# Routing of a mixture of experts: most tiles routed before the last images are done, and the slot table from one chain of products

**Profile.** One profiled execution on the slowest core, in us unless ns is written; L12 is line 12 of the kernel. 1 busy time (PEld: TensorE's weight loads), 2 busy tenths in 40 slices (PEclk: granted clock), 3 DMA queues, 4 the chain that ended last, 5 costly groups with the idle time before them and its releaser, 6 DMA issues.

```text
span 1077.6 us, 24425 instructions
## 1 busy us (share of the span) xinstructions
PE 953.4 (88%) x7603; PEld 691.5 (64%) x7604; DVE 700.3 (65%) x1816; ACT 498.9 (46%) x1017; POOL 521.3 (48%) x612
## 2 busy tenths in 40 slices
PE   6989999999999999998773239999999999999994
PEld 5767555555555555555442228888888888888883
DVE  6987667777788878888736825464546464645462
ACT  3668655666666666766651113232322222222220
POOL 6011002456555555555564334555555555565643
PEclk9989988888899989999875559999999999999997
DMA  8001112333333323333344023343434423444430
GB/s 252 4 2 50 41 41 73 97 100 89 91 98 94 97 78 93 101 101 111 95 129 61 0 49 64 71 71 72 70 65 71 73 58 64 73 73 72 72 54 5
DMA packets 118305, 80.22 MB, mean 74 GB/s; under 512 B 64576, under 2 KB 110944, under 8 KB 118112
## 3 DMA queue, kind: packets, MB, share of 16 engines
q1 hardware_dynamic: 96656, 53.88, 18.2%
q0 software_dynamic: 20240, 24.77, 14.3%
q10 hardware_dynamic: 1344, 0.74, 0.3%
HBM read 35.00 MB, written 22.84 MB: 54 GB/s over the span
## 4 chain that ended last, share of the span: by engine, by line
PE 73%; DVE 15%; issue 5%; ACT 2%; DMA 2%; POOL 1%; SPq 1%; POOLq 0%; DVEq 0%; ACTq 0%
PE acc L2177 20%; PE big L2167 18%; PE big L1865 6%; PE acc L1924 5%; DVE work L1349 4%; PE py L1858 4%; PE py L1836 3%; PE py L1936 2%; PE acc L1836 2%; PE px L1806 2%; DVE work L1233 2%; PE px L1814 1%; PE px L1798 1%; PE big L1752 1%; PE big L1759 1%
## 5 line engine op out<-in xcount | busy, mean ns | idle before, releaser
L1130 ACT ACTIVATE work<-big,work 128x256 f32<-128x256 f32 x312 | 122.1, 476 | 286.1 <-DVE work L1637 264.9
L2167 PE MATMUL big<-work,expert_w 128*128 128x256 f16 x1872 | 212.6, 274 | 12.6 <-DMA work<-work 12.1
L2177 PE MATMUL acc<-expert_w,work 128*128 x1872 | 213.6, 274 | 10.1 <-DVE work L1637 8.6
L1349 DVE TENSOR_REDUCE work<-big 128x4 f32<-128x1024 f32 x128 | 155.7, 1216 | 82.5 <-PE big L1865 82.4
L2177 PEld LDWEIGHTS acc<-expert_w,work 128*128 128x128 f16 x1872 | 180.8, 98 | 42.4 <-issue 20.0
L2167 PEld LDWEIGHTS big<-work,expert_w 128*128 x1872 | 183.9, 98 | 35.2 <-issue 13.2
L728 POOL DMA_INDIRECT out<-work,sidx x78 | 142.8, 1831 | 48.5 <-POOL sidx L725 33.6
L1657 DVE SCALAR_TENSOR_TENSOR work<-acc,work 128x256 f32<-128x256 f32 x78 | 34.2, 480 | 182.8 <-PE acc L2177 182.8
L1865 PE MATMUL big<-work 64*128 64x256 f16 x1024 | 105.6, 293 | 17.6 <-DVE work L1349 12.7
L719 POOL DMA_INDIRECT work<-m_rows,gidx x78 | 78.7, 1008 | 44.9 <-POOL gidx L716 33.0
L1637 DVE TENSOR_TENSOR work<-work 128x1024 bf16<-128x1024 f32 x78 | 95.6, 1225 | 2.7
(11 more groups left out here) (317 smaller groups left out, 1550.6 us busy)
## 6 DMA issues: line engine op xcount, KB each, us to landing
work<-in_L_ffn_W SPq DMA_DIRECT2D x64, 256.0 KB, 2.9
work<-expert_w SPq DMA_DIRECT2D x96, 128.0 KB, 2.1
out<-expert_w SPq DMA_DIRECT2D x16, 256.0 KB, 2.2
out<-expert_w POOLq DMA_DIRECT2D x16, 256.0 KB, 4.8
m_rows<-work SPq DMA_DIRECT2D x16, 256.0 KB, 2.8
expert_w<-in_x SPq DMA_DIRECT2D x3, 1024.0 KB, 17.2
work<-m_rows,gidx POOLq DMA_INDIRECT x78, 2.8
work<-work SPq DMA_TRANSPOSE x78
```

Source lines behind the costliest of these rows:

```text
L1130: last = s.activation(hf[:, f, :], big[:, half, k * TT:(k + 1) * TT], ACT.Gelu_apprx_tanh, bias=b1e[:, bass.ds(e * FC + f, 1)], scale=1.0 ...
L1349: v.tensor_reduce(mx[:, :, :, u].rearrange("p c r -> p r c"), big[:, 0, :].rearrange("p (r c k) -> p r c k", r=2, c=NS), AX.X, ALU.max, ne ...
L2167: last = t_.matmul(dst, w[:, bass.ds(e * (NC * F) + (c * F + f * P), P)], x[:, c, :], start=(n == 0 and c == 0), stop=(n == 2 and c == NC ...
L2177: last = t_.matmul(acc[:, 2 * t, :], x[:, f, t * P:(t + 1) * P], w[:, bass.ds(e * (FC * D) + f * D, D)], start=(f == 0 and n == 0), stop=( ...
```

**Old kernel.**

| what | us |
|---|---|
| time, median of 3 runs (lowest, highest) | 1078.91 (1073.04, 1079.08) |
| the profiled execution's own time, and its span | 1079.45, 1077.6 |
| VectorE busy, 540 to 560 / 560 to 580 / 580 to 600 / 600 to 620 | 6.52 / 8.41 / 16.45 / 17.20 |
| GpSimd busy in the same four stretches | 16.48 / 11.55 / 0.47 / 9.52 |
| TensorE's granted clock in the same four stretches | 0.84 / 0.59 / 0.50 / 0.50 |
| VectorE idle before 548.27, 560.98, 566.86 | 5.78, 7.89, 3.87 |
| the six low halves of the last weights (L1509) on VectorE, from 568.80 | 3.69 |
| first product of the experts' stage | at 638.38 |

**Reference program.**

```python
xt = m.reshape(-1, Dd)                       # 4096 tokens, 256 wide
probs = jax.nn.softmax(xt @ Wg, axis=-1)     # 8 experts
wts, idx = jax.lax.top_k(probs, K)           # K = 2
wts = wts / jnp.sum(wts, axis=-1, keepdims=True)
h1 = jax.nn.gelu(jnp.einsum('td,edf->etf', xt, W1) + b1[:, None, :])
ye = jnp.einsum('etf,efd->etd', h1, W2) + b2[:, None, :]
sel = ye[idx, jnp.arange(T)[:, None], :]
moe_out = jnp.sum(wts[..., None] * sel, axis=1)
```

**Patch.** The routing is cut in two. `early_masks` chooses the experts of the first 26 tiles (images 0 to 12) on VectorE inside round 15; TensorE sums their masks at the start of round 16, and VectorE makes their ranks, positions and coded rows around the last context and the last residual. Behind the last logits stand the six tiles left. The position is kept without the expert's first slot; that is a multiple of 256, so it is added to the high part alone (`offs`). The loop is gone: a coded row is a one-hot of the low seven bits times the token's number, stored as the half-float whose bits are 2048 + token (+ 4096 for the second choice), so that one product with the plain column one-hot carries the whole number. 64 such products add up in `py`, whose bits are read back. Of the six low halves of the last weights that stood ahead of the routing, two stand behind the gates and four behind the slot indices. New buffers lie in areas of the first stage that are no longer read.

```diff
+        def early_masks():
+            dve.wait_ge(r_pool, 3)
+            v.tensor_copy(iota_f, iota_i)
+            rstep(v.tensor_copy(code_u, code_i))
+            v.tensor_copy(code, code_u.bitcast(F16))
...
+            logit_read.wait(dve, NA // 2 - 1, 1)
+            choose_two(0, NA)
...
+        def code_rows(lo, hi):
+            for n in range(lo, hi):
+                v.tensor_scalar(coded[:, n, :], iota_h, posb[:, n:n + 1], code[:, n:n + 1], ALU.is_equal, ALU.mult).then_inc(coded_ready, 1)
...
+        early_sums = column_sums(0, NA, 1)
+        ranks(0, NA, early_sums)
+        rstep(v.tensor_copy(early, early_sums[:, NA - 1, :]))
+        context(B - 1, 1)
+        positions(0, NA)
+        code_rows(0, 12)
+        residual(B - 1)
+        residual_stats(B - 1)
+        code_rows(12, 2 * NA)
...
+        choose_two(NA, NTL)
         rstep(v.tensor_tensor(mx2, mx2, mx1, ALU.subtract))
...
+        last_low(2)
+        last_low(3)
+        late_ = column_sums(NA, NTL, 2)
...
+        ranks(NA, NTL, late_)
+        positions(NA, NTL)
+        rstep(v.tensor_tensor(spread_base.rearrange("p (n e) -> p n e", e=E), masks.rearrange("p (n e) -> p n e", e=E),
+                              firsts.unsqueeze(1).broadcast_to([P, 2 * NTL, E]), ALU.mult))
+        rstep(v.tensor_reduce(offs, spread_base.rearrange("p (n e) -> p n e", e=E), AX.X, ALU.add))
...
+        def columns_hot(g):
+            v.tensor_tensor(col_hot[g], iota_h[:, 0:NCOL].unsqueeze(1).broadcast_to([P, HB, NCOL]),
+                            posa[:, g * HB:(g + 1) * HB].unsqueeze(2).broadcast_to([P, HB, NCOL]), ALU.is_equal).then_inc(hot_ready, 1)
+
+        for g in range(5):
+            columns_hot(g)
+        code_rows(2 * NA, 2 * NTL)
+        for g in range(5, 8):
+            columns_hot(g)
...
+        dve.wait_ge(r_pe, 3)
...
+        for k in (0, 1, 4, 5):
+            last_low(k)
...
+            if i == B:
+                pe.wait_ge(tri_ready, 1)
+                negmT_ready.wait(pe, B - 1, 1)
+                pe.wait_ge(r_dve, ROUTE_EARLY)
+                route_sums(0, NA)
...
+        pe.wait_ge(r_dve, ROUTE_MASKS - 1)
+        route_sums(NA, NTL)
...
+        for n in range(2 * NTL):
+            if n % HB == 0:
+                pe.wait_ge(hot_ready, n // HB + 1)
+            if n == 2 * NA:
+                pe.wait_ge(coded_ready, 2 * NTL)
+            last = t_.matmul(py[:, 0:NCOL], coded[:, n, :], col_hot[n // HB][:, n % HB, :], start=(n == 0), stop=(n == 2 * NTL - 1))
```

More of the change, by code:

```diff
@@ L40 @@
 NCOL = NSLOT // P
+NTL = 2 * B
+NA = 2 * (B - 3)
 EPS = 1e-5
@@ L191, in build @@
     iota_i = wk(P).bitcast(I32)
[L192 to L195, removed]
+    code_i = wk(2 * NTL).bitcast(I32)
+    code_u = wk(NTL).bitcast(U16)
+    wk(112)
     at_fixed = at[0]
@@ L208, in build @@
     qst, kst = ([v3(t.bitcast(F16), 8) for t in stack_] for stack_ in (qst_f, kst_f))
+    stacks_at, vext_at = at[0] - 6144, at[0]
     vext = wk(1024).rearrange("p (c h e) -> p c h e", c=NS, h=H)
@@ L257, in build, with taker, take @@
     b1e = wk(E * FC)
-    rt = lambda n: wk(n)
-    NTL = 2 * B
     te3 = lambda t: t.rearrange("p (t e) -> p t e", e=E)
-    mask1, mask2, cmask, cand, lrest, ra, rb_, rank = (rt(NTL * E) for _ in range(8))
-    mx1, mx2, pick = rt(NTL), rt(NTL), rt(NTL)
     wts = sb("wts", [P, NTL, 2])
-    pos = rt(2 * NTL)
+    def taker(area, lo, hi):
+        free = [lo]
+        def take(n):
+            free[0] += n
+            assert free[0] <= hi, (free[0], hi)
+            return area[:, free[0] - n:free[0]]
+        return take
@@ new lines, in build @@
+    rt = taker(mats, 0, 1024)
+    masks = rt(2 * NTL * E)
+    mask1, mask2 = masks[:, 0:NTL * E], masks[:, NTL * E:]
+    spread_base = rt(2 * NTL * E)
+    cand, lrest = spread_base[:, 0:NTL * E], spread_base[:, NTL * E:]
+    tcmp = spread_base[:, 0:NT * E]
+    tok, emp, dest = (mask1[:, n * NCOL:(n + 1) * NCOL] for n in range(3))
+    slot16 = mask2[:, 0:NCOL // 2]
+    rt = taker(mats, 1024, 1536)
+    pos, offs = rt(2 * NTL), rt(2 * NTL)
+    lower = rt(E * E).rearrange("p (e j) -> p e j", e=E)
@@ L265, in build @@
     pos_i, posa_i, posb_i = (rt(2 * NTL).bitcast(I32) for _ in range(3))
     posa, posb = rt(2 * NTL), rt(2 * NTL)
[L267 to L270, removed]
+    rt = taker(mats, 2048, 2560)
     iota_f = rt(P)
     iota_h = rt(P // 2).bitcast(F16)
-    iota_p = rt(1)
-    jstep = rt(16)
-    slot_f = rt(NCOL)
-    HB = 8
-    hotb = rt(HB * P).bitcast(F16).rearrange("p (u n b) -> p u n b", u=2, n=HB)
-    hot1 = rt(HB * NCOL).bitcast(F16).rearrange("p (u n a) -> p u n a", u=2, n=HB)
@@ L280, in build @@
[L280 to L283, removed]
+    jstep, tef, code = rt(16), rt(NT), rt(2 * NTL)
+    mx1, mx2, pick = rt(NTL), rt(NTL), rt(NTL)
+    ntile, tbase, tend, firsts, early = (rt(E) for _ in range(5))
+    rt = taker(work, stacks_at + 2048, stacks_at + 3072)
+    cmask, rank = rt(NTL * E), rt(NTL * E)
+    HB = 8
+    hot_of = lambda t: t.bitcast(F16).rearrange("p (n a) -> p n a", n=HB)
@@ L284, in build @@
+    col_hot = [rt(HB * NCOL // 2)]
+    cmp = rt(E * 16)
+    rt = taker(work, stacks_at + 64, stacks_at + 1024)
+    col_hot += [rt(HB * NCOL // 2) for _ in range(3)]
+    rt = taker(work, stacks_at + 3072, stacks_at + 4096)
+    col_hot += [rt(HB * NCOL // 2) for _ in range(3)]
+    rt = taker(mats, 1536, 2048)
+    col_hot += [rt(HB * NCOL // 2)]
+    col_hot = [hot_of(t) for t in col_hot]
+    coded = work[:, vext_at:vext_at + NTL * P].bitcast(F16).rearrange("p (n b) -> p n b", b=P)
     tex = sb("tex", [1, NT], I32)
@@ L287, in build @@
     assert at[0] <= at_c, (at[0], at_c)
+    rt = lambda n: wk(n)
     at[0] = at_fixed + E * D + E * FC
@@ L300, in build @@
     ys = v3(wk(512), 2)
-    ident_bf = sb("ident_bf", [P, P], BF16)
     img = lambda d: d.rearrange("(i t p) d -> i p t d", t=NS, p=P)
@@ L361, in build @@
     tri_ready = sem("tri_ready")
-    ROUTE_RANKS = 45
     img_done_act, img_done_pe = sem("img_done_act"), sem("img_done_pe")
     r_dve, r_pool, r_act, r_pe, r_ld = sem("r_dve"), sem("r_pool"), sem("r_act"), sem("r_pe"), sem("r_ld")
-    hot_ready, hot_cols = Count(sem("hot_ready"), 2), Count(sem("hot_cols"), 2)
-    hot_rows, hot_used = Count(sem("hot_rows"), 2), Count(sem("hot_used"), 2)
+    hot_ready, coded_ready = sem("hot_ready"), sem("coded_ready")
     route_done = sem("route_done")
@@ L377, in build @@
     gates_in, gate_chain, bias_ready = sem("gates_in"), Count(sem("gate_chain"), 1), Count(sem("bias_ready"), 1)
-    ROUTE_GATES = 18
-    ROUTE_MASKS = 15
+    ROUTE_EARLY, ROUTE_MASKS, ROUTE_GATES = 14, 44, 47
     def expert(eng, j):
@@ L568, in _ @@
         g.iota(iota_i, pattern=[[1, P]], base=0, channel_multiplier=0).then_inc(r_pool, 1)
-        g.iota(iota_pi, pattern=[[0, 1]], base=0, channel_multiplier=1).then_inc(r_pool, 1)
-        g.iota(slot_i, pattern=[[P, NCOL]], base=2 * T + P, channel_multiplier=1).then_inc(r_pool, 1)
-        g.memset(zero16, 0.0).then_inc(r_pool, 1)
+        g.iota(code_i[:, 0:2 * NA].rearrange("p (k t) -> p k t", k=2), pattern=[[T, 2], [P, NA]], base=2048, channel_multiplier=1).then_inc(r_pool, 1)
+        g.iota(code_i[:, 2 * NA:].rearrange("p (k t) -> p k t", k=2), pattern=[[T, 2], [P, NTL - NA]], base=2048 + P * NA,
+               channel_multiplier=1).then_inc(r_pool, 1)
         pool.wait_ge(const_pool, 5)
@@ L704, in _ @@
         pool.wait_ge(img_done_act, 1)
-        for c in (src_ready, dst_ready, hot_cols):
+        for c in (src_ready, dst_ready):
             c.open(pool)
[L707 to L711, removed]
         def gather(j, u):
@@ L1115, in _ @@
         s.activation(wts[:, :, 1], mx2, ACT.Exp).then_inc(r_act, 1)
[L1116 to L1120, removed]
         act.wait_ge(route_done, 1)
@@ L1409, in image_round @@
                 context(c1, 1)
+            if i == B - 1:
+                early_masks()
             if is_image(n1):
@@ L1509, in last_low @@
             v.scalar_tensor_tensor(lo[:, part_], last_raw[k], WS, hi[:, part_], ALU.mult, ALU.subtract).then_inc(last_lo, 1)
[L1511 to L1523, removed]
         rsteps = [0]
@@ L1529, in rstep @@
             dve.wait_ge(r_dve, rsteps[0])
[L1531 to L1551, removed]
@@ L1552, in _, with choose @@
-        choose(te3(lrest), mx2, mask2)
+        tiles = lambda t, lo, hi: te3(t)[:, lo:hi]
+        def choose(lo, hi, l, mx_, mask):
+            n = hi - lo
+            row = lambda t: t[:, lo:hi].unsqueeze(2).broadcast_to([P, n, E])
+            experts = iota_f[:, 0:E].unsqueeze(1).broadcast_to([P, n, E])
+            cand_ = tiles(cand, lo, hi)
+            rstep(v.tensor_reduce(mx_[:, lo:hi], l, AX.X, ALU.max))
+            rstep(v.tensor_tensor(cand_, l, row(mx_), ALU.is_lt))
+            rstep(v.scalar_tensor_tensor(cand_, cand_, 16.0, experts, ALU.mult, ALU.add))
+            rstep(v.tensor_reduce(pick[:, lo:hi], cand_, AX.X, ALU.min))
```

(108 more changed lines are left out.)

**After the run.** The edit saved 1.2% of the run time.

The changed kernel takes 1066.63 us (median of 10 runs, 1059.61 to 1073.90) against 1078.87 (10 runs, 1073.04 to 1082.55): a ratio of 0.9882, with an interval of 0.9860 to 0.9904. It is 12.2 us faster, where 22 were forecast. One figure above has to be mended: the slot table has 78 x 128 entries, two columns for each expert tile of 256 rows, and not 39 x 128.

What follows compares the result with a forecast made beforehand. The chain of waits from the last logits to the slot indices, 49.5 us, was taken as the bound; 26.3 us would remain, saving 23.2 less 1.5 for delays, about 22: 1057 us, between 1049 and 1065.

Steps and rivals of the forecast that it cites:

- The late routing: Routing left behind the last image's logits, up to the slot indices: forecast 26.3 us in place of 49.5.
- TensorE's 64 products: In the late routing: 9.7 us at 0.15 us each, with VectorE making their operands faster than that.
- the short steps ahead of them: Late routing ahead of the 64 products, from choosing for six tiles to the first column one-hot: 14.2 us.
- the indices: Last piece of the late routing, behind the 64 products: 2.4 us.
- The choice of 26 tiles: Early choice on VectorE: about 12 steps of 0.38 us and some copies, 5.7 us, inside its 5.78 us wait before 548.27.
- The sums: Sums for the 26 early tiles: said to fit the 7.89 us in which VectorE waited before 560.98.
- A delay of 1.5 us ahead of the last residual: Positions and twelve coded rows, about 4 us, just fill 3.87 us before the last residual; 1.5 us charged for delays.
- The coded rows: Early rows: twelve counted with the positions, about 4 us together; all 52 priced only in the slower case, 61 us.
- the forecast's case for a slower kernel: Coded rows share GpSimd's busy stretch at 1.18 us each: a loss of 24 us, 1103 us; slower by over 1% 0.03.
- The low halves behind the slot indices: Four low halves of the last weights, moved behind the slot indices: said to run during the gather's latency.

**Why the prediction held in direction and missed in size.**

The main cause first. The kernel became 12.2 us faster because the routing behind the last logits shrank from 49.4 to 24.3 us; it did not become 22 us faster because the early routing needs 37.3 us of VectorE, beside 27.0 that were free, and pushes the last logits and the late routing back. It needs so much because GpSimd works beside it and holds VectorE's steps up: by the shortest durations that the traces show for these steps it would be about 24 us, less than was free (an estimate: the constants 1.1, the choice 4.9, the sums 3.9, the positions 2.4, and 11.7 for 52 rows at 0.22 to 0.23 each). The 37.3 is VectorE's busy time from the last but one context to the first late choice (42.31 and 5.53 us) less the 10.54 of the run in which nothing was routed early. The stretch up to the first late choice grew from 38.5 to 49.4 us; to the 37.7 of that run it is 11.7 more.

- **The late routing (forecast 26.3 us, measured 24.3): near, though by two misses.** The forecast let TensorE's 64 products set the end, at 0.15 us each, the time of a product with 156 columns. With 78 columns they took 5.6 us in all, 0.087 each, and VectorE set the end: 8.5 us for one-hots and rows, and 1.6 for the table of the tiles' experts, which had no term of its own. The two nearly cancel; the 2 us are mostly the short steps ahead of them and the indices, each a little shorter than forecast.
- **The choice of 26 tiles in 5.7 us, into a gap of 5.78: wrong, it took 9.3** with its constants. The forecast put undisturbed durations into time in which VectorE was idle, and left out that GpSimd was busy in it. A two-input step of 0.37 us became 0.66 to 1.32 and ended when GpSimd's instruction did. The sums, forecast to fit into 7.89 us, took 9.4, and the last context started five us after TensorE had its products ready, 5.2 later than before, counted from the second half of the context ahead of it. This is the step that failed.
- **A delay of 1.5 us ahead of the last residual, for positions and twelve rows: near, it was 1.2** (7.1 us from the last context to the residual in place of 5.9). By the same count the last logits came 5.5 us later than before: the 5.2 of the choice and the sums and these 1.2, less 0.9 that the way from the residual to the logits was shorter.
- **The coded rows: 40 of the 52 early ones had no term in the sum.** They stood only in the forecast's case for a slower kernel, at 1.18 us each. Undisturbed, rows follow each other at about 0.23 us (12 in 2.76), beside GpSimd at 0.37 on average (40 in 14.79). That put the first late choice 5.5 us behind the last logits. At 0.23 us the 40 would have taken 9.2 us (an estimate), just the time from their start to the last logits (583.16 to 592.34): leaving them out of the sum failed by the same cause, GpSimd's work beside them. So the forecast's case for a slower kernel had the right mechanism, at three times the price that was measured.
- **The low halves behind the slot indices are not quite free.** GpSimd's first copy of indices took 0.58 us in place of 0.18 beside them, and the way to the experts' first product 10.5 in place of 9.9.

The forecast for the three stretches (from that second half to the last logits, on to the first late choice, and on to the slot indices) was 66.2 us (39.9 and 26.3) against 88.0 before, and 73.7 were measured: 4.0 and 5.5 us too little for what lies ahead of the first late choice, 2.0 too much for what follows. The experiments share out the loss. With GpSimd's splits near the end cut, the stretches fell by 8.3 us and the kernel took 1060.28 us (0.9815 of the time before); with 51 of the 52 early rows left out they fell by 5.7; with both by 11.3, to 62.4. The first two overlap, since the rows are among the instructions that are held up. TensorE's clock, granted at 0.66 over the first stretch in place of 0.72, is not behind the loss: from the last projection to the last logits it was 14.8 us with one early row, at a granted clock of 0.50, and 14.8 with nothing routed early, at 0.61.

The Trainium skill, "SBUF — State Buffer", section "Who interferes with whom", says that VectorE and GpSimd share a pair of ports: a VectorE instruction with two inputs in SBUF contends with a GpSimd instruction that reads it, copies and tensor_scalar can contend when they use both ports, a reduction never does, and the later one is blocked for the whole of the other. The traces agree for the choice and for single copies: 0.37 us became 0.66 to 1.32 for two-input steps that began while a GpSimd instruction ran, and a 16-element copy took 1.23, each to the end of that instruction, while every reduction took 0.37. The 2.65 us of one step of the sums, which began ahead of the multiply that it waited out, they leave open.

What remains open is some 3 us between the stretches and the times: with nothing routed early the stretches are 6.8 us shorter than before, of which the gather takes 0.6 back, and the time only 3.0 us. The experts' stage, from its first product to the end, was 439.2 us in the profiled execution before, 439.4 in that of the changed kernel and 441.4 in that one; no run tells whether that is the change or the spread of executions.

**What to carry to other kernels.**

Idle time of an engine is room only for work that runs at its own pace there: look at what the neighbour does in the same microseconds, and price each moved step by a row taken beside a busy GpSimd. Add up all the work that moves, down to the small instructions in a loop, and set it at those prices against the idle time of the whole stretch (here 37 us against 27, where undisturbed durations give about 24), not only gap by gap. Where an engine sits on the chain between two others, work put ahead of its turn delays the chain: here the last context started five us after its products were ready.

**What the runs showed of the hardware that was not expected.**

- VectorE's two-input steps were not held up by GpSimd's writing alone: in the run with zeros written in place of some of GpSimd's splits a 208-element step beside the memsets (0.5 us each) took 0.37 us, while three short one-input steps, casts and a product with a constant, rose from about 0.2 to between 0.44 and 0.60 us.
- GpSimd lost little beside the rows: its multiply on the way to the last logits took 1.33 us there and 1.26 without them (but 1.68 in the kernel before, beside the last of VectorE's low halves of 0.6 us each), while VectorE's 40 rows took 14.79 us in place of the 9.2 that 0.23 us each would give.
- A coded row of 128 half-floats with two per-partition operands follows the one before at 0.22 to 0.23 us, at under three quarters of the 0.31 us that one takes from start to end.
